# Edges stored as 0 and -1, and GpSimd's low part ordered behind the clip bound

## The diff under test

`edge` now holds -1 on an edge and 0 elsewhere. The mask g is the logical and of step and edge (1 or 0), n is g + edge (0 or -1), and for wide and narrow tiles alike the rest is multiplied with the same weights; the negated copies of the y columns and their semaphore are gone. In layer 0 the clip bound is made right behind the edge conversion, in the same unit, and GpSimd's low part of that unit waits for it.

```diff
 # GpSimd, layer 0
             def low0(k):
                 pool.wait_ge(s_e0, k + 1)
+                if k % H == 1 and k // H + 1 < STEPS:
+                    pool.wait_ge(s_ch, k // H + 2)
...
 # GpSimd, layer 1
-            def make_y(r):
-                _, kh, place_h = W_PIECES[r]
-                q = 2 * place_h + kh
-                tiles = slice(PT * kh, PT * kh + PT, 2 if q < WIDE_ALL else 1)
-                at = slice(y_at(q, 0), y_at(q, PT - 1) + 1)
-                pool.wait_ge(s_wh, r + 1)
-                nc.gpsimd.tensor_scalar(y_hi[:, at, :], w_hi[:, place_h, tiles, DV:DX], -1.0, 0.0,
-                                        ALU.mult, ALU.add).then_inc(s_yp, 1)
-                pool.wait_ge(s_wlo, r + 1)
-                nc.gpsimd.tensor_scalar(y_lo[:, at, :], w_lo[:, place_h, tiles, DV:DX], -1.0, 0.0,
-                                        ALU.mult, ALU.add).then_inc(s_yp, 1)
...
-                make_y(r)
...
 # TensorE, layer 1
                 if jt % PT == 0:
-                    pe.wait_ge(s_yp, 2 * r + 2)
+                    pe.wait_ge(s_wh, r + 1)
+                    pe.wait_ge(s_wlo, r + 1)
...
-                    for w, y in ((w_hi, y_hi), (w_lo, y_lo)):
-                        if both:
-                            last = nc.tensor.matmul(o[:, DV:DX], edge[:, jt, (t0 + t) * P:(t0 + t + 1) * P],
-                                                    y[:, y_at(q, jt), :], start=False, stop=False,
-                                                    skip_group_check=True)
-                        else:
-                            last = nc.tensor.matmul(o[:, DV:DX], n_bufs[:, made % 4, tok], w[:, h, jt, DV:DX],
-                                                    start=False, stop=False, skip_group_check=True)
+                    rest = edge[:, jt, (t0 + t) * P:(t0 + t + 1) * P] if both else n_bufs[:, made % 4, tok]
+                    for w in (w_hi, w_lo):
+                        last = nc.tensor.matmul(o[:, DV:DX], rest, w[:, h, jt, DV:DX],
+                                                start=False, stop=False, skip_group_check=True)
...
 # VectorE, make_edge
-                                        0.0, None, ALU.not_equal).then_inc(s_edge, 1)
+                                        0.0, 1.0, ALU.is_equal, ALU.subtract).then_inc(s_edge, 1)
 # VectorE, make_clip
+                if s >= 2:
+                    dve.wait_ge(s_cl, H * (s - 1))
...
-                                        2 * CLIP, -CLIP, ALU.mult, ALU.add).then_inc(s_ch, 1)
+                                        -2 * CLIP, -CLIP, ALU.mult, ALU.add).then_inc(s_ch, 1)
 # VectorE, mask1: g, then n
-                                        ALU.min).then_inc(s_g, 1)
+                                        ALU.logical_and).then_inc(s_g, 1)
...
-                                            ALU.subtract).then_inc(s_n, 1)
+                                            ALU.add).then_inc(s_n, 1)
...
 # VectorE, the loop over units
                 if k % H == 1 and s < STEPS:
                     make_edge(s)
-                if k % H == 2 and s < STEPS:
                     make_clip(s)
```

More of the change, by code:

```diff
@@ L53 @@
 PT = NT // 2
-WIDE = PT // 2
-WIDE_ALL = PIECES // 2
-Y_TILES = WIDE_ALL * WIDE + (PIECES - WIDE_ALL) * PT
 DMA = 16
@@ L98, in narrow_before @@
     return sum(not wide(p, jt) for p, jt in SEQ[:m])
-def y_at(q, jt):
-    return q * WIDE + jt % PT // 2 if q < WIDE_ALL else WIDE_ALL * WIDE + (q - WIDE_ALL) * PT + jt % PT
 def side_jobs():
@@ L225, in build @@
                  "parts": 1024, "ctx": 2048}
-        sizes1 = {"w_hi": H * NT * DX // 2, "w_lo": H * NT * DX // 2, "y_hi": Y_TILES * DV // 2,
-                  "y_lo": Y_TILES * DV // 2, "steps": 2 * HALF, "g": 2 * HALF, "n": 2 * HALF,
+        sizes1 = {"w_hi": H * NT * DX // 2, "w_lo": H * NT * DX // 2, "steps": 2 * HALF, "g": 2 * HALF, "n": 2 * HALF,
                   "ctx1": NT * F, "prod_b": PT * DX}
@@ L256, in build @@
         w_lo = place["w_lo"].bitcast(F16).rearrange("p (h t d) -> p h t d", h=H, t=NT)
-        y_hi = place["y_hi"].bitcast(BF16).rearrange("p (t d) -> p t d", d=DV)
-        y_lo = place["y_lo"].bitcast(F16).rearrange("p (t d) -> p t d", d=DV)
         step_bufs = place["steps"].bitcast(BF16).rearrange("p (u n) -> p u n", u=4)
@@ L335, in build @@
         s_wlo = sem("w_low_made")
-        s_yp = sem("y_made")
         s_st = sem("steps_made")
@@ L834, in sums1 @@
                 h = W_PIECES[r][2]
-                q, made = 2 * h + jt // PT, narrow_before(m)
+                made = narrow_before(m)
                 both = wide(p, jt)
                 if jt % PT == 0:
-                    pe.wait_ge(s_yp, 2 * r + 2)
+                    pe.wait_ge(s_wh, r + 1)
+                    pe.wait_ge(s_wlo, r + 1)
                 pe.wait_ge(s_g, m + 1)
```

## What the kernel has to compute

```python
# layer 0: clipped attention by chunks of 256 keys, softmax in each chunk, summed over chunks
scores = jnp.clip(einsum('bhnd,bhjcd->bhnjc', q, kc) / sqrt(Dh), -10.0, 10.0)
scores = jnp.where(mask == 0, -10.0, scores)
ctx = jnp.einsum('bhnjc,bhjcd->bhnd', softmax(scores, axis=-1), vc)
out = layernorm(ctx @ Wo.T + bo + x, gamma, beta); x = layernorm(x + out)
# layer 1: graph attention
Wh = (h @ W); e = s_src[:, :, None, :] + s_dst[:, None, :, :]
e = jnp.where(e > 0, e, 0.2 * e); e = jnp.where(adj != 0, e, -inf)
h_out = jnp.einsum('bijh,bjhd->bihd', softmax(e, axis=2), Wh)
x = layernorm(x + elu(h_out))
```

## The kernel as it stood

| what | value |
|---|---|
| time, median of 3 runs (lowest to highest) | 610.85 us (610.47 to 611.7) |
| the profiled execution: its time; span of its slowest core | 617.75 us; 616.0 us |
| busy on that core: TensorE, VectorE, ScalarE, GpSimd | 515.4, 511.6, 450.1, 346.9 us |
| clip of scores, VectorE, 128 times | 154.8 us, 1210 ns each |
| edge conversion, VectorE, 32 times | 34.6 us, 1081 ns each |
| clip bound, VectorE, 32 times | 26.6 us, 831 ns each |
| mask g, VectorE, 144 times | 106.6 us, 774 ns each |
| mask n, VectorE, 42 times | 31.1 us, 741 ns each |
| low part, GpSimd, 112 times | 219.5 us, 1969 ns each |
| negated y copies, GpSimd, 20 times | 10.1 and 8.8 us (high and low) |
| context matmuls of layer 0 waiting for VectorE's addition | 26.9 us |

### One profiled run, no edit

The page is one execution under the profiler, slowest core; times in us unless marked ns, Lnnn a source line. Parts: engine busy times, 40 slices in busy tenths (PEclk is TensorE's granted clock), DMA queues, the critical chain, the costliest instruction groups (busy, mean ns, idle before and its releaser), DMA issues.

```text
span 616.0 us, 21533 instructions; the slowest of 8 cores (600.7 to 616.0 us)
## 1 busy us (share of the span) xinstructions
PE 515.4 (84%) x9166; PEld 425.8 (69%) x9166; DVE 511.6 (83%) x904; ACT 450.1 (73%) x907; POOL 346.9 (56%) x246
## 2 busy tenths in 40 slices
PE   4799798799778898988998886889777779997992
PEld 3577576567555666665786565788777679997992
DVE  1488789888989999899899983846999999996874
ACT  1387676688788987869977884457976678895694
POOL 0266455676988978889788985622755550000102
PEclk9899999999999999999999988879998998997997
DMA  7543725231223231232321005010130361310013
GB/s 187 136 89 99 161 78 137 60 116 36 70 71 104 75 99 37 72 98 78 104 64 42 3 1 103 3 36 2 31 43 3 37 156 19 38 23 17 4 38 102
DMA packets 32191, 41.13 MB, mean 67 GB/s; under 512 B 2592, under 2 KB 20704, under 8 KB 32096
## 3 DMA queue, kind: packets, MB, share of 16 engines
q1 hardware_dynamic: 31120, 38.97, 26.2%
q10 hardware_dynamic: 976, 0.79, 0.5%
HBM read 29.23 MB, written 4.23 MB: 54 GB/s over the span
## 4 chain that ended last, share of the span: by engine, by line
PE 33%; DVE 25%; ACT 17%; issue 13%; DMA 6%; SPq 3%; POOL 2%; DVEq 0%; ACTq 0%; POOLq 0%
PE ps L851 10%; DVE room L1293 8%; ACT room L936 6%; PE ps L804 6%; DVE room L1348 5%; PE ps L785 5%; PE ps L856 4%; ACT ps L970 4%; DMA room<-room 4%; ACT room L1022 2%; PE ps L686 2%; PE ps L728 2%; PE ps L860 2%; DVE room L1318 2%; DMA adj_in<-a_scratch 2%
## 5 line engine op out<-in xcount | busy, mean ns | idle before, releaser
L532 POOL TENSOR_TENSOR room<-room 128x1024 f16<-128x1024 f32 x112 | 219.5, 1969 | 96.5 <-ACT room L936 91.1
L936 ACT ACTIVATE room<-room,consts 128x1024 f32<-128x1024 f32 x128 | 148.2, 1157 | 66.8 <-DVE room L1293 65.9
L851 PE MATMUL ps<-room 128*128 128x130 bf16 (+3 forms) x2048 | 173.4, 216 | 27.5 <-DVE room L1348 14.5
L804 PEld LDWEIGHTS ps<-room 128*128 128x128 bf16 (+1 forms) x4096 | 139.3, 99 | 62.7 <-issue 43.6
L804 PE MATMUL ps<-room 128*128 128x65 bf16 (+1 forms) x4096 | 146.5, 195 | 32.3 <-DVE room L1318 26.9
L1022 ACT ACTIVATE room<-adj_in,b_step 128x1024 bf16<-128x1024 f32 (+1 forms) x144 | 142.0, 1043 | 40.3 <-DVE room L1348 34.1
L1293 DVE SCALAR_TENSOR_TENSOR room<-ps,clip_hi 128x1024 f32<-128x1024 f32 x128 | 154.8, 1210 | 11.3 <-PE ps L785 10.4
L851 PEld LDWEIGHTS ps<-room 128*128 128x128 bf16 x2048 | 132.4, 100 | 32.6 <-DVE room L1348 16.8
L785 PE MATMUL ps<-room 128*128 128x512 f16 x512 | 133.2, 383 | 10.4 <-DMA room<-room 10.4
L856 PE MATMUL ps<-room,edge 128*128 128x65 bf16 x1376 | 129.2, 197 | 3.1 <-issue 3.1
L1348 DVE TENSOR_TENSOR room<-room,edge 128x1024 bf16<-128x1024 bf16 (+1 forms) x144 | 106.6, 774 | 19.2 <-ACT room L1022 11.0
(11 more groups left out here) (125 smaller groups left out, 521.8 us busy)
## 6 DMA issues: line engine op xcount, KB each, us to landing
adj_in<-adjT SPq DMA_DIRECT2D x32, 512.0 KB, 3.9
room<-room SPq DMA_DIRECT2D x32, 128.0 KB, 2.4
adj_in<-a_scratch SPq DMA_DIRECT2D x8, 512.0 KB, 8.6
room<-room SPq DMA_DIRECT2D x32, 64.0 KB, 2.1
xk<-x SPq DMA_DIRECT2D x4, 512.0 KB, 4.2
x_scratch<-xk SPq DMA_DIRECT2D x4, 512.0 KB, 3.5
xt_wh<-x_scratch SPq DMA_DIRECT2D x1, 2048.0 KB, 10.9
xt_wh<-xT SPq DMA_DIRECT2D x3, 512.0 KB, 6.2
```

What stands on the lines that cost most here:

```text
L532: nc.gpsimd.tensor_tensor(probs_lo[:, k % LOWS, :, :], probs[:, k % PROBS, :, :], probs_hi[:, k % PROBS, :, :], ALU.subtract).then_inc(s_l ...
L804: last = nc.tensor.matmul(ps[:, 4 + k % 2, t * DV:t * DV + width], p[:, slot, j, t * P:t * P + P], v[:, c, h, j, :], start=(j == 0 and t = ...
L851: last = nc.tensor.matmul(o[:, 0:DX if both else DV], g_bufs[:, m % 4, tok], w[:, h, jt, 0:DX if both else DV], start=first, stop=False, s ...
L936: nc.scalar.activation(probs[:, k % PROBS, :, :], probs[:, k % PROBS, :, :], ACT.Exp, scale=0.125, bias=consts[:, 0:1]).then_inc(s_e0, 1)
```

## Timing with the edit

The kernel now needs 1.4% more time.

The kernel became slower: 623.07 us (median of 4 runs, 617.3 to 627.62) against 610.66 us before (median of 4, 609.69 to 611.7); the ratio is 1.0142, with a 95% interval of 1.0088 to 1.0196. Some executions of every kernel show a lower granted clock of TensorE on part of the cores and take longer, and the ratios leave these out (here the one of 627.62 us). The profiled execution took 620.39 us, its slowest core 618.6 us.

The account below looks back on a forecast made before the run. VectorE was taken to bound layer 1, VectorE and TensorE in turn layer 0; the main lever was VectorE's and GpSimd's waits. 610.85 - 5 - 2 - 4 = about 600 us, range 591 to 609, faster 0.76.

Parts of the forecast that it names:

- 5 us from fewer stalls of layer 1's masks: Layer 1, 440 to 540 us: removing GpSimd's negated copies returns about a quarter of VectorE's 17.5 us of mask stalls.
- 2 us in the opening of layer 1: Opening of layer 1: first negated copies, about 1.9 us, no longer stand ahead of the norm factors on GpSimd; 2 us.
- 4 us in layer 0: Layer 0: holding GpSimd shortens clip bounds and edges, about 18 us of VectorE time; 4 us let through.
- The way to slower that was named: Mask as logical operation loses the minimum's rate: 0.5 us more on 112 full masks, near 660 us; slower overall 0.15.

## Afterwards

### Why the prediction was wrong

The prediction was 600 us, from three wins: 5 us from fewer stalls of layer 1's masks, 2 us in the opening of layer 1, and 4 us in layer 0. The kernel took 623.07 us against 610.66, a ratio of 1.0142 (1.0088 to 1.0196).

**The main cause of the loss is the clip bound's place right behind the edge conversion.** Both run on VectorE, and both can be held up by an operation that GpSimd started first; now both stand ahead of the same clip of scores. Four arrangements of layer 0, all with the new layer 1, show it:

| clip bound | GpSimd's low part | ratio to the kernel before (95%) |
|---|---|---|
| one unit later | free | 0.9919 (0.9869 to 0.9968) |
| one unit later | waits for the edge conversion | 1.0004 (0.9949 to 1.0059) |
| right behind the edge conversion | free | 1.0483 (1.0373 to 1.0593) |
| right behind the edge conversion | waits for the clip bound (the change) | 1.0142 (1.0088 to 1.0196) |

With the old layer 1, the change's order in layer 0 alone gave 1.024 (1.0074 to 1.0407). From the tenth edge conversion to the last context matmul, layer 0 took 249.2 us before, 249.1 with the new layer 1 and the old order in layer 0, and 257.4 with the change; TensorE's waits for the additions of layer 0 rose from 26.9 to 39.5 us.

**The step that failed** is that holding GpSimd back would bring the clip bounds near 0.4 us, shorten the edge conversions too, and save VectorE about 18 us, of which 4 would come through.

- The median clip bound did fall, from 642 to 427 ns. But clip bounds and edge conversions together only went from 61.2 to 59.5 us: 1.7 us saved, not 18. The wait holds only the low part of its own unit. On each core, 16 to 19 of the 32 edge conversions were still held up by a low part that had started before them (18 to 20 in the kernel before), and all of them together took 36.9 us in place of 34.6. Of the clip bounds 7 or 8 still took over 0.6 us (15 or 16 before): two met the low part of the unit before, and the others an addition or a multiplication that GpSimd makes for the layer's residual and norm, which the wait does not hold either. In one of these units the low part started 20 ns ahead of the clip bound, which then took 2.15 us, and TensorE stood 2.27 us.
- The prediction named the preceding low part, but for the edges alone, and it took the stalls as a sum over the layer. The sum says little. In the 23 steps of that stretch (four units each, from clip of scores to clip of scores), edge conversions and clip bounds together took the same time after as before, within 0.1 us, and yet the steps took 8.0 us more (sums of the cores' medians). Four steps make 7.5 us of it. In two the edge conversion met a low part that had only just started, took 2.27 us in place of 1.02, and the steps lost 1.7 and 1.4 us; in two the clip bound took 2.00 and 2.15 us in place of 0.40 and 0.72, and they lost 1.8 and 2.6. With GpSimd held but the clip bound one unit later, none of these four moved. In two other steps the two operations together became 1.6 us shorter, and the steps only 0.6 us. Why the exchange is so uneven was not taken apart.
- Without the hold, stalls also pile up in one unit. In the kernel before a stall of the edge conversion and one of the clip bound fell into two units, each ahead of its own clip of scores. With the clip bound right behind and GpSimd free, both were held up in the same unit in 17 to 21 of 32 steps (6 or 7 with the change); one such unit showed an edge conversion of 2.19 us and a clip bound of 2.00 us in a row, and TensorE stood 3.71 us.
- Bunching costs something even when hardly anything is held up: with GpSimd's low parts cut to an eighth, the same stretch of layer 0 took 232.4 us with the clip bound one unit later and 236.4 us bunched. Of these 4 us the clip bounds' own longer times are 1.5; the rest was not taken apart, and how much of the change's 8 us it is can't be told, since the stalls differ.

The Trainium skill, "SBUF — State Buffer", section "SBUF: two separate sides", says that VectorE (in certain modes, or with two inputs in SBUF) and GpSimd share a port pair as an exclusive lock: whichever starts first has it for the whole instruction, and the other blocks. The traces agree: a clip bound that met a low part of 1.89 us lasted 2.15 us, and one that met none 0.43 us.

**Layer 1 came out in the forecast direction, but not by the forecast mechanism.** The forecast was 7 us in all. With the new layer 1 and the old order in layer 0 the kernel gave a ratio of 0.9919, about 5 us (4.0 us on cores with a mean granted clock of 0.96 or more). Over all runs traced, cores with a granted clock of 0.95 or more (rounded) in layer 1 took 221.3 us for it in its old form (median of 14) and 218.1 in its new one (of 35).

- The 5 us from fewer mask stalls did not come. Masks g and n together take 102.9 + 34.8 = 137.7 us of VectorE after and 106.6 + 31.1 = 137.7 before, and the masks between 440 and 540 us average 946 and 953 ns. The prediction priced the copies by their share of GpSimd's time (8.5 of 38 us, which of 17.5 us of stalls is 3.9 us and not 5). But of some 23 us by which the masks of the profiled core exceeded their shortest times before, only 1.9 us fell on masks that overlapped most with a copy; 16.5 us fell on GpSimd's products for the weights and their low parts. After, the total was still 23 us, 18.7 of it on the products: they moved into the gap.
- The opening's 2 us was nearly right in size, by luck. On the cores with a granted clock of 0.95 or more, the first pass was scaled 74.5 us after the end of layer 0 before (median of seven) and 72.7 us after it with the new layer 1 and the old layer 0 (of six); from there to the scaling of the last pass both took nearly the same time, 148.8 and 148.1 us. But the reason given, norm factors that come earlier because no copies stand ahead of them, did not happen: the last operation of their first set started 17.3 us after the end of layer 0 before and 17.5 with the change, that of the second 25.4 and 25.6 (medians of the cores). Where in the opening the time was won was not taken apart.

**The way to slower that was named did not occur.** A mask that is slower as a logical and would have cost 56 us by the prediction's own figures (0.5 us on each of 112 masks, which gives 667 us and not 660). But the mask as a logical and has a median of 684 ns, as it had as a minimum; the edge as two operations (is equal, then minus 1) has a minimum of 659 ns against 662.

What stays open: layer 0 also lost some 2 us before its tenth edge conversion, where the loads make the cores differ by more than that.

### What to carry to other kernels

When two engines hold each other up, don't price a hold by the stalls that it should remove: look at what is already queued on the engine that is held, since a wait on one operation leaves the ones ahead of it free to collide. Read stalls by the step of the pipeline that they fall into, not as a sum: here the sum stayed the same and 8 us were lost. Two operations that can each be held up by 2 us are better put into different units than side by side, even if the sum gets smaller. And work taken off an engine in contention returns stalls only where it caused them and where nothing else of that engine moves into the gap; look at which of its operations the stalls overlap, and compare the busy time of the other engine before and after, not the length of the work that was taken out.

### What the hardware showed that was not expected

Taking almost all of GpSimd's low parts away (an eighth is left) cut the layer-0 stretch from 249.1 to 232.4 us, though TensorE's matmuls there are the same. It brought the edge conversion's median from 1016 to 666 ns and the clip bound's from 588 to 396 ns. In the order of before, then, GpSimd's low parts cost layer 0 some 17 us, of which TensorE's matmuls waited 4.0 to 4.6 us for the low parts themselves.

A clip bound right behind its edge conversion takes 426 ns at least, and 385 to 393 one unit later (the shortest of each core): some 35 ns more, with or without the low parts.
